# Late projections of a mixer: weights kept and loaded ahead, and the B and C rows loaded between the last weight loads

## The edit

The late jobs take the chunks in another order: 14, 15, 0, 1, ..., 13. The weights of chunks 14 and 15 are still in the ring from the early jobs and are not loaded again. The weights of chunks 0 to 4 are loaded during the last early jobs (behind the loads for jobs 13, 14 and 15) into the room of the C rows, whose S4 contents are no longer needed. The other nine chunks come through the ring; the first of these loads waits for early job 13. The early B and C rows are staged behind the fifth of them. The four groups of DRAM rows, which were issued behind the last weight load, are now issued one behind each of the last four weight loads. GpSimd's broadcasts wait in addition until the seventh late projection has read the weights out of the C room.

```diff
--- before.py
+++ after.py
@@ -66,7 +66,7 @@
 WX_BEHIND = 5
 SILU_TEXT = {12: (0, 1, 2), 13: (3, 4), 14: (5,), 15: (6,)}
 S4_ROOT_AFTER, S4_TRANSPOSE_AFTER, S4_COPY_AFTER = 11, 13, 14
-MS_EARLY_AT, SQUARES_EARLY_AT, ROOTS_EARLY_AT, RMS_EARLY_BEFORE, BC_EARLY_AFTER = 4, 2, 4, 6, 11
+MS_EARLY_AT, SQUARES_EARLY_AT, ROOTS_EARLY_AT, RMS_EARLY_BEFORE, BC_EARLY_AFTER = 4, 2, 4, 6, 4
 WARM_PRODUCTS = 2
 BC_DVE, BC_PE = 3, 6
 STAGED, SPREAD = 4, 8
@@ -83,6 +83,7 @@
 
 
 RING_W = 3
+RESIDENT, AHEAD = 2, 5
 WAKE_PRODUCTS, TOGETHER = 12, 2
 W_PLACE = RING_W * KC * P + TXT_TILES * L + DC * RBC
 
@@ -160,6 +161,7 @@
         room_c = keep["c_bc"][:].rearrange("p n t -> p (n t)")
         mag = room_c[:, 0:HS * NV].rearrange("p (h v) -> p h v", h=HS)
         kout = room_c[:, HS * NV:HS * NV + QH * NB].rearrange("p (h v) -> p h v", h=QH)
+        w_ahead = room_c[:, 0:AHEAD * KC * P].rearrange("p (r k t) -> p r k t", r=AHEAD, k=KC)
         h_re, h_im, h_sg = (sb(f"t_h{x}", [P, HH, NB2]) for x in ("re", "im", "sg"))
         w = sb("t_w", [P, (HH + 1) * NA])
         w_tmp = sb("t_w_tmp", [P, HH, NA])
@@ -210,6 +212,7 @@
         u_conv = {kind: [sem(f"u_conv_{kind}{x}") for x in range(2)] for kind in (EARLY, LATE)}
         u_act = {kind: sem(f"u_act_{kind}") for kind in (EARLY, LATE)}
         CST = 12
+        wa_ld = sem("wa_ld")
         res_ld, st_ld, spread = sem("res_ld"), sem("st_ld"), sem("spread")
         block = ctx.enter_context(nc.Block())
 
@@ -225,6 +228,8 @@
         part_of = {EARLY: slice(LATE_SLOTS, WARM), LATE: slice(0, LATE_SLOTS)}
         of_part = lambda t, kind: t.rearrange("p (x t) -> p x t", x=2)[:, :, part_of[kind]]
         packed = lambda t: t.rearrange("p (x t) -> p x t", x=2)
+        BEHIND = DC - RESIDENT - AHEAD
+        chunk_of = lambda kind, c: c if kind == EARLY else (c - RESIDENT) % DC
         jobs = [(kind, c) for kind in (EARLY, LATE) for c in range(DC)]
         E2_CHUNK = 3 * VH // TOK
         early = slice(PAD + HS, PAD + TOK)
@@ -259,26 +264,35 @@
                 sp.wait_ge(s4_st, DMA * 4 * (x + 1))
                 sp.dma_start(s4_rows[heads[x], :], a["s4_scr"][heads[x], :]).then_inc(ks_ld[x], DMA)
 
-            for j in range(RING_W, 2 * DC):
+            for j in range(RING_W, DC):
                 load_wu(j)
                 if j == RING_W + 1:
                     sp.dma_start(w_x, a["w_x"]).then_inc(cst_ld, DMA)
-                if j == DC + RING_W:
+                for x in range(2):
+                    if j == S4_AFTER[x] + RING_W:
+                        store_s4(x)
+                        load_s4(x)
+                if j >= S4_AFTER[1] + RING_W:
+                    for r in range(2 * (j - S4_AFTER[1] - RING_W), min(2 * (j - S4_AFTER[1] - RING_W) + 2, AHEAD)):
+                        sp.dma_start(w_ahead[:, r], a["w_u"][r]).then_inc(wa_ld, DMA)
+            lo = 0
+            for r in range(BEHIND):
+
+                sp.wait_ge(u_mm, (DC - 2, DC + 1, DC + 2)[r] if r < RING_W else DC + AHEAD + r)
+                sp.dma_start(w_u[:, (DC + r) % RING_W], a["w_u"][AHEAD + r]).then_inc(wu_ld[(DC + r) % RING_W], DMA)
+                if r == 1:
                     sp.wait_ge(ln_tr, TXT_TILES + 1)
                     sp.dma_start(xs[:], a["rows"][WARM:WARM + P, :]).then_inc(res_ld, DMA)
-                if j == DC + BC_EARLY_AFTER:
+                if r == BC_EARLY_AFTER:
                     sp.wait_ge(ssm_ok, 1)
                     for g in range(STAGES):
                         stage_bc(sp, halves_of(ssmT[R:R + N])[:, :, BC_LATE:], ssmT[R + N:RBC, WARM + BC_LATE:], stage, g, st_ld)
                     sp.dma_start(halves_of(a["bc_scr"])[:, :, BC_LATE:], halves_of(ssmT[R:RBC, :])[:, :, BC_LATE:]).then_inc(keep["bc_st"], DMA)
-
-                for x in range(2):
-                    if j == S4_AFTER[x] + RING_W:
-                        store_s4(x)
-                        load_s4(x)
-            sp.wait_ge(keep["bc_st"], DMA)
-            for g, lo in enumerate(EARLY_FROM):
-                load_bc(sp, a["bc_scr"], keep["b_bc"], keep["c_bc"], slice(BC_LATE, WARM), lo, (*EARLY_FROM, N)[g + 1], keep["bc_ld"][g])
+                if r > BC_EARLY_AFTER:
+                    if r == BC_EARLY_AFTER + 1:
+                        sp.wait_ge(keep["bc_st"], DMA)
+                    for g in range(r - BC_EARLY_AFTER - 1, r - BC_EARLY_AFTER):
+                        load_bc(sp, a["bc_scr"], keep["b_bc"], keep["c_bc"], slice(BC_LATE, WARM), EARLY_FROM[g], (*EARLY_FROM, N)[g + 1], keep["bc_ld"][g])
 
         @block.scalar
         def _(act):
@@ -343,14 +357,14 @@
             def silu(pair):
 
                 for kind, c in pair:
-                    u = of_part(u_all[:, c], kind)
+                    u = of_part(u_all[:, chunk_of(kind, c)], kind)
                     act.wait_ge(u_conv[kind][c % 2], TAPS * (c // 2 + 1))
                     act.activation(u, u, ACT.Silu).then_inc(u_act[kind], 1)
 
             def warm_u(c):
 
                 act.wait_ge(u_mm, DC + c + 1)
-                act.activation(raw[:, c, s4_warm], late_ps[c % 4], ACT.Identity, scale=second_half).then_inc(u_warm, 1)
+                act.activation(raw[:, chunk_of(LATE, c), s4_warm], late_ps[c % 4], ACT.Identity, scale=second_half).then_inc(u_warm, 1)
 
             def squares(kind):
 
@@ -438,6 +452,7 @@
             pool.wait_ge(res_ld, DMA)
             residual(slice(P, L))
             pool.wait_ge(st_ld, DMA * 2 * STAGES)
+            pool.wait_ge(u_mm, DC + RESIDENT + AHEAD)
             for n in range(SPREAD):
                 g, q = divmod(n, STAGED)
                 for to, row in ((halves_of(keep["b_bc"][:, n]), stage[0]), (keep["c_bc"][:, n], stage[1])):
@@ -570,9 +585,10 @@
                 for c in pair:
                     if kind == LATE:
 
+                        at = chunk_of(kind, c)
                         dve.wait_ge(u_warm, c + 1)
-                        dve.scalar_tensor_tensor(out=raw[:, c, s4_full], in0=late_ps[c % 4], scalar=first_half,
-                                                 in1=raw[:, c, s4_full], op0=ALU.mult, op1=ALU.add).then_inc(u_blend, 1)
+                        dve.scalar_tensor_tensor(out=raw[:, at, s4_full], in0=late_ps[c % 4], scalar=first_half,
+                                                 in1=raw[:, at, s4_full], op0=ALU.mult, op1=ALU.add).then_inc(u_blend, 1)
                     else:
                         dve.wait_ge(u_early, c + 1)
                         if c >= E2_CHUNK:
@@ -580,13 +596,14 @@
                 for step in range(TAPS):
                     k = (TAPS - 1 + step) % TAPS
                     for c in pair:
+                        chunk = chunk_of(kind, c)
                         counter, at = u_conv[kind][c % 2], TAPS * (c // 2)
-                        tap, u = conv_w[:, c * TAPS + k:c * TAPS + k + 1], of_part(u_all[:, c], kind)
-                        r = of_part(raw[:, c, k:k + TOK], kind)
+                        tap, u = conv_w[:, chunk * TAPS + k:chunk * TAPS + k + 1], of_part(u_all[:, chunk], kind)
+                        r = of_part(raw[:, chunk, k:k + TOK], kind)
                         if step == 0:
                             if kind == LATE:
                                 dve.wait_ge(u_blend, c + 1)
-                            dve.tensor_scalar(u, r, tap, conv_b[:, c:c + 1], ALU.mult, ALU.add).then_inc(counter, 1)
+                            dve.tensor_scalar(u, r, tap, conv_b[:, chunk:chunk + 1], ALU.mult, ALU.add).then_inc(counter, 1)
                         else:
                             dve.wait_ge(counter, at + step)
                             dve.scalar_tensor_tensor(out=u, in0=r, scalar=tap, in1=u, op0=ALU.mult, op1=ALU.add).then_inc(counter, 1)
@@ -639,6 +656,19 @@
                 if whole:
                     last.then_inc(u_mm, 1)
 
+            def project_late(c):
+
+                if RESIDENT <= c < RESIDENT + AHEAD:
+                    pe.wait_ge(wa_ld, DMA * AHEAD)
+                    weights = w_ahead[:, c - RESIDENT]
+                else:
+                    j = DC + c - RESIDENT - (AHEAD if c >= RESIDENT else 0)
+                    pe.wait_ge(wu_ld[j % RING_W], DMA * (j // RING_W + 1))
+                    weights = w_u[:, j % RING_W]
+                for m in range(KC):
+                    last = pe.matmul(late_ps[c % 4], weights[:, m, :], xsT[:, m, :], start=(m == 0), stop=(m == KC - 1))
+                last.then_inc(u_mm, 1)
+
             def s4_positions(x):
 
 
@@ -653,7 +683,8 @@
 
             def wx(kind, c):
                 pe.wait_ge(u_act[kind], c + 1)
-                pe.matmul(ssm_ps[kind][0:RBC, 0:SIZE[kind]], w_x[:, RBC * c:RBC * c + RBC], of_part(u_all[:, c], kind),
+                chunk = chunk_of(kind, c)
+                pe.matmul(ssm_ps[kind][0:RBC, 0:SIZE[kind]], w_x[:, RBC * chunk:RBC * chunk + RBC], of_part(u_all[:, chunk], kind),
                           start=(c == 0), stop=(c == DC - 1)).then_inc(wx_mm[kind], 1)
 
```

(4 more changed lines are left out.)

## The computation

```python
h = s4d_kernel(log_dt, x, B, inv_A_real, A_imag, 1024)      # 128 rows per batch
h = concatenate([h, txt], axis=1)                            # 640 rows of 1024
# mixer on layernorm(h)
proj = hidden_states @ W_in.T
u, gate = split(proj, 2, axis=-1)                            # 2048 features each
x = causal depthwise convolution of u, 4 taps
u = silu(x + conv_b)
ssm_p = u @ Wx.T
dt, Bm, Cm = split(ssm_p, [R, R + N], axis=-1)               # R = 64, N = 16
dt, Bm, Cm = rmsnorm(dt), rmsnorm(Bm), rmsnorm(Cm)
delta = softplus(dt @ Wdt.T + dt_bias)
state = exp(delta * A) * state + (delta * u) * B_t           # scan over the rows
y_t = einsum('bdn,bn->bd', state, C_t)
y = (y + u * D_param) * silu(gate)
h = h + y @ W_out.T
h = h + experts(layernorm(h))                                # top 16 of 64, rank 8
```

## Where the time went without the edit

| | us |
|---|---|
| time, median of 3 runs | 707.47 (704.07 to 715.28) |
| time of the profiled execution | 706.55 |
| span of its slowest core (core 2 of 8; 695.1 to 704.8) | 704.8 |
| VectorE busy | 612.2 (87%) |
| TensorE busy | 600.4 (85%) |
| ScalarE busy | 417.1 (59%) |
| GpSimd busy | 414.2 (59%) |
| DMA moved | 50.66 MB, mean 72 GB/s |

### Its profile

One profiled execution on the slowest core, in us unless ns is written; L12 is line 12 of the kernel. 1 busy time (PEld: TensorE's weight loads), 2 busy tenths in 40 slices (PEclk: granted clock), 3 DMA queues, 4 the chain that ended last, 5 costly groups with the idle time before them and its releaser, 6 DMA issues. The chain is left out here.

```text
span 704.8 us, 8511 instructions; the slowest of 8 cores (695.1 to 704.8 us)
## 1 busy us (share of the span) xinstructions
PE 600.4 (85%) x2306; PEld 336.0 (48%) x2306; DVE 612.2 (87%) x1190; ACT 417.1 (59%) x1011; POOL 414.2 (59%) x190
## 2 busy tenths in 40 slices
PE   5979999999866687687598898898888679998997
PEld 5824444478643354343344444454454345454543
DVE  4999898749837999999999999999999999996722
ACT  2560113225337678777878888888888788761210
POOL 0180000021509989979879989989989989861100
PEclk9989999999986869988989999999999999999999
DMA  8131233147735006100000110200103200004401
GB/s 250 51 122 60 75 102 93 60 149 203 195 77 140 33 0 233 40 1 32 33 1 32 31 63 30 76 19 32 33 0 106 107 4 27 1 0 123 165 31 45
DMA packets 25624, 50.66 MB, mean 72 GB/s; under 512 B 5136, under 2 KB 13608, under 8 KB 25192
## 3 DMA queue, kind: packets, MB, share of 16 engines
q1 hardware_dynamic: 24712, 47.02, 21.8%
q10 hardware_dynamic: 864, 3.10, 1.5%
HBM read 48.18 MB, written 1.92 MB: 71 GB/s over the span
## 5 line engine op out<-in xcount | busy, mean ns | idle before, releaser
L988 POOL TENSOR_TENSOR drive<-du,raw_bc 128x1280 f32<-128x1280 f32 (+1 forms) x97 | 263.3, 2730 | 32.6 <-DVE pair L1026 21.0
L1026 DVE TENSOR_TENSOR_SCAN pair<-pair,drive 128x642 f32<-128x642 f32 x96 | 144.0, 1500 | 0.4 <-issue 0.4
L1156 PE MATMUL y_ps<-s4T,ident 128*128 128x320 f32 x256 | 91.1, 482 | 44.0 <-DVE s4T L1032 43.9
L900 ACT ACTIVATE pair<-span,a_par 128x320 f32<-128x320 f32 x256 | 124.9, 518 | 0.0
L638 PE MATMUL u_ps<-xnT,w_place 128*128 128x512 f32 (+1 forms) x352 | 114.6, 485 | 7.7 <-ACT raw_bc L299 5.2
L1156 PE MATMUL y_ps<-prod,ident 128*128 128x320 f32 x256 | 89.5, 475 | 21.4 <-DVE prod L1032 21.4
L891 ACT ACTIVATE warm_decay<-span,a_par 128x320 f32<-128x320 f32 x128 | 66.8, 522 | 44.9 <-DVE warm_decay L1020 44.9
L1156 PEld LDWEIGHTS y_ps<-s4T,ident 128*128 128x128 f32 x256 | 49.0, 205 | 90.0 <-DVE s4T L1032 70.9
L1098 PE MATMUL dt_ps<-xnT,w_g_sb 128*128 128x320 f32 x256 | 88.1, 455 | 0.0
L638 PEld LDWEIGHTS u_ps<-xnT,w_place 128*128 128x128 f32 x352 | 57.6, 193 | 61.8 <-issue 52.0
L988 POOL TENSOR_TENSOR w_place<-du,raw_bc 128x1280 f32<-128x1280 f32 x32 | 78.4, 2450 | 4.1 <-DVE pair L1026 3.7
(11 more groups left out here) (254 smaller groups left out, 889.5 us busy)
## 6 DMA issues: line engine op xcount, KB each, us to landing
w_place<-in_w_u SPq DMA_DIRECT2D x31, 512.0 KB, 4.0
w_g_sb<-in_w_g SPq DMA_DIRECT2D x16, 512.0 KB, 3.5
w_place<-in_w_out SPq DMA_DIRECT2D x4, 1280.0 KB, 9.6
w_place<-in_w_out SPq DMA_DIRECT2D x3, 1024.0 KB, 7.4
w_place<-in_rows ACTq DMA_DIRECT2D x4, 512.0 KB, 8.4
w_a_sb<-in_w_a SPq DMA_DIRECT2D x1, 2048.0 KB, 12.1
w_b_sb<-in_w_b SPq DMA_DIRECT2D x1, 2048.0 KB, 15.2
raw_bc<-bc_scr SPq DMA_DIRECT2D x8, 186.0 KB, 7.6
```

The lines of the kernel that those rows point to most:

```text
L900: act.activation(by_state(p)[:, x, 1:], span[:, c % 2, step], ACT.Exp, scale=a_par[:, k:k + 1]).then_inc(fexp_ok, 1)
L988: pool.tensor_tensor(to, steps_u, rows, ALU.mult).then_inc(drive_ok, many)
L1026: dve.tensor_tensor_scan(states[p % 2], states[p % 2], drive[p % RING_U][:, 1], 0.0, ALU.mult, ALU.add).then_inc(scan_ok, 1)
L1156: mm = pe.matmul(y_ps, ident[:], prod[p % RING_C][:, x], start=False, stop=(n == N - 1 and x == PAIR - 1))
```

## On the chip

The edit cost 1.3% of the run time.

The changed kernel took 715.76 us (median of 4 runs, 712.33 to 717.58) against 707.12 us before in the same session; the ratio is 1.0131 with a 95% interval of 1.0071 to 1.0191. It is slower, on the side that was forecast, but outside the range of 704.5 to 715. In some executions the cores of one die run several per cent longer at a lower granted clock; medians of times include them, ratios leave them out.

The account below looks back on a forecast made before the run. The start of the scan stage was taken as the bound: 2 us saved, 8.4 us added by row groups, last projection at 192, chain end near 204, scan 2.6 us later at 204.5. Predicted 710 us, range 704.5 to 715.

Parts of the forecast that it names:

- the side that was forecast: Whole kernel: slower, with the scan beginning 2.6 us later and 710 us predicted; within 2% was given 0.96.
- the weights kept and loaded ahead would win nothing in time: Late projections: removing weight waits alone gives nothing, since the projection chain had 3 to 4 us of slack.
- this term: Weight waits before the last late projection: 2 us saved, moving its start from 185.57 to near 183.5 us.
- GpSimd's end would hardly move: End of the front part: GpSimd's row broadcasts start from the same staging, behind the ninth projection; last operation began at 200.51.
- The rival: GpSimd's end, freed by rows issued some 5 us earlier: scan begins 4 us earlier, 703.5 us; no separate chance given.
- The step that failed: SyncE's queue: three row groups ahead of the last weight load cost 2.8 us each, 8.4 us; last projection near 192.
- The slack: Projection chain before the scan: 3 to 4 us to spare, as GpSimd's last operation began only at 200.51 us.
- the scans would follow unchanged: Scans behind the late projections: unchanged after a scan start 2.6 us later.

## Afterwards

### Why the direction was right and the size too small

The main cause: the four groups of DRAM rows were issued between the last weight loads of the late projections, so the last three weight loads stood on SyncE's queue behind slow row transfers. The last four weight loads landed 10.8 us after their issue (median, slowest core) instead of 4.4 us with the rows behind the weights. The last late projection started at 199.0 us instead of 184.7 (medians of the eight cores), and the scan behind it at 212.1 instead of 200.1. With the four groups put back behind the last weight load, and all else of the change kept, the kernel took 706.17 us, a ratio of 0.9993 to the kernel before. The kernel before with only the rows put between the weight loads took 712.93 us, a ratio of 1.0116, where the whole change had 1.0131.

Point by point:

- That the weights kept and loaded ahead would win nothing in time was right. With them and with the rows behind the weights, the last projection started at 183.9 us, 0.8 us earlier than before, and the time was equal. The 2 us estimated for this term were too many: they went by some 3 us of waits for weights, and the profile before has 1.5 us in three waits on its slowest core. The front part ended with GpSimd on five of the eight cores anyway.
- That GpSimd's end would hardly move was right: its last scaling started at 198.3 us before and at 197.0 after. The rival, that this end was held by the DMA traffic of the rows and would come 4 us earlier, is not borne out: it moved by 1.3 us while the rows were issued 5 us earlier, and it no longer set the end.
- The step that failed is the price of the rows ahead of the last weights. It was put at 2.8 us a group, 8.4 us for three, from the pace at which the groups had been issued one behind the other at the end. That put the last projection near 192 us; it started at 199.7 us on the slowest core. The measured delay against the order with all rows behind was 15.1 us in the whole change, and 11.7 us when the rows alone were moved in the kernel before. With one group between the weight loads the delay was already 10.1 us; the next two added 5.0. So the pace was a fair price for the later groups and far too low for the first. Issue pace tells when SyncE gets free, not how long a load behind it waits. The time to landing stood in the profile before: a median of 7.6 us for the B rows (and 9.2 us for the C rows, from 180 to 200 us) beside 4.0 us for a weight load:

```profile
w_place<-in_w_u SPq DMA_DIRECT2D x31, 512.0 KB, 4.0
...
raw_bc<-bc_scr SPq DMA_DIRECT2D x8, 186.0 KB, 7.6
```

- Why the first group is so dear is shown in part. With all 128 partitions reading the same DRAM rows, the DMA engines were fully busy while they moved 88 to 102 GB/s from 180 to 184 us, and a 744-byte packet took 87 ns on average. With the same packets from distinct addresses it took 44 ns, and the last projection came 7.4 us earlier. With half of the row bytes it came 4.9 us earlier. Why a slow spell falls on the first group is open. GpSimd's broadcasts run at that time (175 to 184 us), but they aren't needed for one: with the rows on ScalarE's queue, the DMA engines were fully busy at 41 to 60 GB/s from 200 to 204 us too, when GpSimd and the weight loads were done.
- The delay had two parts that the estimate didn't tell apart: waiting on the queue, and a late issue, since SyncE itself stood 5.3 us in the issue of the second group (3.87 and 1.46 us) before it could issue the next weights. With the rows on ScalarE's queue the weights landed after 6.9 us, the last projection started at 189.5 us, and the time was 707.3 us, that of before. The Trainium skill, page DMA: Bandwidth & Descriptors, section Queues, rings and completion order, says that each DMA engine takes turns between the queue rows it has work for; the 6.9 us against 10.8 agree with that. The section Issuing engines are not separate DMA queues of the same page of the Trainium skill says that issuing from several engines saves only issue time; here the landing time shrank too, but the row groups were issued 2 to 9 us later, so this run can't decide it.
- The slack was put at 3 to 4 us by the slowest core. By the medians, 2.7 us of the delay were absorbed: the gap from the start of the late ssmT rows to the scan's first matmul fell from 3.6 to 0.9 us. So 14.3 us of delay (with 0.4 us more from a longer chain) became 12.0 us at the start of the scan.
- That the scans would follow unchanged was wrong by almost 4 us, in the good direction. From the scan's first matmul to the end of the span the median core took 501.3 us before and 497.4 after. About 3 us of it lie right at the start: the step product of the second chunk came 8.55 us after the first matmul before, and 5.5 us after (medians). The rows point to TensorE's clock, though no run changed that alone. Before, TensorE had idled 5.9 us in front of the scan on the slowest core, waiting for GpSimd, and ran at half clock until 208 us (us, PE busy, granted clock, DMA share, GB/s); its second step product came after 8.6 us:

```profile
201.90:204.00 2.10, 2.07 (x4) 0.50 0.10 19
204.00:206.00 2.00, 2.00 (x6) 0.50 0.01 1
206.00:208.00 2.00, 2.00 (x7) 0.50 0.15 46
```

After, on the slowest core, it had been at work until 1.8 us before, began at 0.96 and fell to half clock for a while; the product came after 7.2 us:

```profile
213.60:215.60 2.00, 1.92 (x7) 0.96 0.07 17
215.60:217.60 2.00, 2.00 (x8) 0.50 0.11 33
217.60:220.00 2.40, 2.40 (x12) 0.73 0.94 70
```

Five of the eight cores of the changed kernel needed only 5.5 us; core 0, one of them, had a granted clock of 1.00 from 210 to 218 us. Where the last 0.9 us come from is open.

Together: 12.0 us later at the scan, 3.9 us given back by the median core, and 8.6 to 9.3 us in the time of the slowest one.

### What to carry to other kernels

Before a transfer is put ahead of another one on the same queue, look up how long it takes to land and how many GB/s it moves while the DMA engines are busy, not how fast it was issued: a group of 744-byte packets, with all partitions reading the same DRAM rows, held a 512 KB weight load for some 7 us here (11.1 us to its projection, where loads without rows ahead landed in 4.4). Transfers that nobody waits for soon belong behind the ones on the path, or on a queue of their own. And loading weights ahead pays only if the stage's end hangs on them; here the scan began 3.6 us after the late ssmT rows, on most cores because of GpSimd.

### What the hardware showed beyond that

TensorE's clock fell during the waits for weights: after 7.02 us without work, the sixteen matmuls of the projection at 188.17 us took 3.65 us instead of 2.02, and the granted clock from 186 to 188 us was 0.50, which is 1.2 GHz. The Trainium skill, page TensorE: Matmul & The Clock Gate, section HAM oscillation, describes such a pattern, a tile that starts cold behind each DMA wait. The trace agrees for the waits of 7.02 and 3.37 us; behind the wait of 1.56 us the projection took 2.02 us, as at full clock. The last projection of the slowest core was one of the slow ones (3.75 us), so there 1.7 us of half clock stood on the path. In the kernel with one group between, the fourteenth projection took 3.76 us and the next followed without a wait for weights, so its 1.7 us stood on the path too.

In the profiled execution of the changed kernel, TensorE's granted clock was 0.90 to 0.92 from 147.6 to 165 us and 0.86 to 0.93 from there to 175 us, on all eight cores, while TensorE was busy almost throughout (17.17 us or more of the first 17.40). The same stretches with the rows behind the weights, in another session, had 1.00. The cause is open. It can have a small part in the result: the staging behind the ninth projection was issued at 171.0 us in the changed kernel and at 169.2 us with the rows behind the weights (medians of the eight cores). So up to 1.8 us of the 15.1, and up to 0.9 us of the 5.0 put down to the second and third group, may be the clock's. The kernel before with the rows between, at 1.00 in both stretches, still had its last projection 11.7 us late.
